# Splitting the last expert's weights on GpSimd, one-pass masks and the value bias on VectorE in a conv, attention and experts kernel

## The chip, the cores and the metric

The kernel runs on all 8 cores of one Trainium2 chip, one image for each core; the weights are the same for all. The time is the device time of the slowest core, in microseconds (us). Each core has TensorE (PE, matmuls), VectorE (DVE), ScalarE (ACT), GpSimd (POOL) and SyncE (SP, which issues transfers), and each takes its own list of instructions in order.

## What is computed

The input is 8 images of 128 channels by 16 x 16 pixels. In short:

```python
x = x + conv_attention(group_norm(x))       # 1x1 and depthwise 3x3 convs, linear attention over 8 heads, silu, 1x1 conv
t = tokens(x)                               # 256 tokens of 128
t = t + window_attention(layer_norm(t))     # 16 window tokens, 240 feature tokens with a band of 17 keys
t = t + experts(layer_norm(t))              # 8 experts, 128 -> 512 -> 128, the best 2 of 8 by a gate
```

The experts, which fill the last 30 us:

```python
weights = softmax(xf @ gate_W + gate_b)
top_w, top_i = top_k(weights, 2)
comb = sum(top_w[..., None] * one_hot(top_i, 8), axis=1)
for e in range(8):
    h = gelu(xf @ W1[e] + b1[e])
    out += comb[:, e, None] * (h @ W2[e] + b2[e])
```

All 8 experts are computed for all tokens and weighted by `comb`, which is zero for six of them.

## The kernel before

Everything of one image stays in on-chip memory: 128 channels as partitions and 256 pixels as columns. The order of work is written out by hand on every engine, with a semaphore for each hand-over. There are three stages: the convolution and its linear attention up to about 25 us, the window attention up to about 41 us, and the experts from there.

**Full precision and split precision.** A plain fp32 matmul is issued as two instructions in the records. In the expert stage each fp32 operand is instead split into a high part (rounded to fp32r, a form that takes one pass) and a low part (the rest), and a product is made of three one-pass matmuls: high x high, low weight x high, high weight x low (`PASSES`). The weights' high parts are made by ScalarE (`high_weights`, L729 to L734) and the low parts by GpSimd (`low_weights`, L882 to L887). There are 16 of these, i = 2e + layer, each 128x512: `w_hi` and `w_ready` count them. ScalarE makes them in its idle times from the convolution on, and the last two, i = 14 and 15 of expert 7, after the gelus of experts 1 and 2 (L847). GpSimd makes its last two after the gate's steps (L914).

**An expert.** `hidden_tile(e, f)` (L621) makes one of four tiles of hidden features in bank f; ScalarE takes the gelu of it (L844), and for tiles 2 and 3 a second gelu that writes the rounded high part (L846); for tiles 0 and 1 VectorE rounds the high part (`high_tiles`, L1113). VectorE makes all low parts (`low_tiles`, L1122). `output_tile(e, f)` (L632) sums the second layer over the four tiles into one of four accumulators, banks 4 to 7. VectorE's `weigh(e)` (L1125 to L1130) adds the bias and multiplies by the weight row of that expert, and GpSimd adds the result to the running sum (L921), VectorE for the last two experts (L1190). TensorE's order is hidden(3), output(2), hidden(4), output(3) and so on (L705 to L710); output(e) needs the accumulator of expert e - 4 weighed (L635). VectorE's order for experts 3 to 7 is high tiles, low tiles, a weighing, low tiles, a weighing, by the table `WEIGHED_AFTER`. `last_output` (L656) makes the eight passes with a high hidden part first and the four with a low one after them; expert 7's low parts come in three pieces (L260).

**The gate.** VectorE, ScalarE and GpSimd make the gate's weights in 18 small steps (`gate_step`) beside experts 0 and 1. TensorE transposes them (L703), ahead of the last tile of expert 1's output; VectorE copies the result to `combT` (L1173); SP stores that to memory and loads it back as four broadcast transfers to all partitions (`share`, L396 to L401), two experts in each. `weigh(0)` waits for the first of them.

**The window attention.** Three masks are put into PSUM by a full-precision matmul with the identity: the band mask into banks 0 (L500) and 1 (L514), the window mask into banks 2 (L518) and 5 (L558). Scores are then added on top. The bias of the value projection is put into bank 7 by two matmuls of a row of ones with the bias (L517), the projection is added (L549), and ScalarE copies the sum to `avn` (L810). The layer norm ahead of it needs the square of the centred image in bank 3: ScalarE makes it (`sq2`, L782), after a table load that follows its silu (L779, L780), then VectorE copies the centred image (`xc2`, L1014). TensorE turns the squares into the variance (L509), ScalarE makes the reciprocal root (`rsqrt`, a log and an exponential), and VectorE multiplies it onto the projections (L1023, L1024) and makes `qwin` (L1027). VectorE's softmax over the band works in two halves: maximum (L1039), sum (L1044), reciprocal (L1049), division (L1053).

## Time and profile before

| | us |
|---|---|
| median of 3 runs | 73.45 (73.4 to 73.57) |
| the profiled execution's own time | 73.17 |
| its span on the slowest core, core 6 | 71.5 |
| spans of cores 0 to 7 | 70.4, 70.2, 71.3, 71.2, 70.6, 70.9, 71.5, 71.3 |
| core 6: TensorE busy | 63.8 (89%) |
| VectorE busy | 45.3 (63%) |
| ScalarE busy | 47.4 (66%) |
| GpSimd busy | 38.2 (53%) |
| granted TensorE clock, mean of core 6 | 1.000 |

The span runs from the first to the last instruction; the time of the execution is 1.7 us longer. Matmuls are pipelined: a record of 0.28 us in a stream whose starts lie 0.12 apart costs 0.12. All times in the text are from the start of core 6's span unless another core is named. PE is TensorE's matmul row and PEld its weight loads; DVE is VectorE, ACT ScalarE, POOL GpSimd, SPq the queue of SyncE's transfers.

### The profile page before, as it was taken

The page shows a single profiled execution, that of the slowest core. Times are in us where ns is not written, and L with a number is a line of the kernel's source. Part 1 is how long each engine was busy: PE and PEld are TensorE (multiplying, and loading weights), DVE is VectorE, ACT ScalarE, POOL GpSimd, SP SyncE. Part 2 cuts the span into 40 slices and gives each one's busy share as a digit, 9 for nine tenths or more (in the row PEclk, how much of TensorE's full clock was granted, in tenths as well). Part 3 has the DMA queues.
Part 4 walks back from the last instruction along what each step waited for, and adds up shares of the span by engine and source line. Part 5 has one row for each costly group of instructions (what it writes and reads, how often), then busy time and mean ns, then how long its engine had stood idle before and what let it go on. Part 6 is the DMA issues. An engine that isn't in the chain of part 4 may idle for free.

```text
span 71.5 us, 1750 instructions; the slowest of 8 cores (70.2 to 71.5 us)
## 1 busy us (share of the span) xinstructions
PE 63.8 (89%) x631; PEld 56.3 (79%) x631; DVE 45.3 (63%) x122; ACT 47.4 (66%) x112; POOL 38.2 (53%) x55
## 2 busy tenths in 40 slices
PE   5999999999969999999999959999878999999900
PEld 5997576999958677787977559997868999999800
DVE  2042116788964255758863087977799598999960
ACT  3404359759669896869358879799591968769100
POOL 3908999995999715002912910077970055649000
PEclk9999999999999999999999999999999999999999
DMA  0947899999950000000000000000016860000002
GB/s 0 227 133 237 302 310 298 306 316 348 330 200 14 0 0 0 5 14 0 0 9 0 0 0 0 0 9 0 0 14 83 247 232 26 5 0 0 0 0 73
DMA packets 2780, 6.67 MB, mean 93 GB/s; under 512 B 450, under 2 KB 979, under 8 KB 2772
## 3 DMA queue, kind: packets, MB, share of 16 engines
q1 hardware_dynamic: 2480, 6.42, 29.4%
q10 hardware_dynamic: 292, 0.15, 0.8%
q8 instruction: 5, 0.08, 0.4%
q14 instruction: 3, 0.02, 0.1%
HBM read 6.43 MB, written 0.14 MB: 92 GB/s over the span
## 4 chain that ended last, share of the span: by engine, by line
PE 66%; DVE 18%; issue 5%; POOL 4%; ACT 3%; DVEq 0%
PE bank L619 9%; PE bank L643 7%; DVE hid_split_lo L1122 7%; PE bank L454 7%; PE bank L423 7%; DVE prod_y L1129 2%; PE bank L589 2%; PE bank L437 2%; PE bank L443 2%; PE bank L530 2%; PE bank L414 1%; DVE hid_split_hi L1113 1%; PE bank L564 1%; PE bank L446 1%; PE bank L447 1%
## 5 line engine op out<-in xcount | busy, mean ns | idle before, releaser
L886 POOL TENSOR_TENSOR w_split_lo<-expert,w_split_hi 128x512 fp32r<-128x512 f32 x16 | 20.5, 1305 | 11.6 <-ACT w_split_hi L734 11.6
L844 ACT ACTIVATE hid<-bank,expert 128x256 f32<-128x256 f32 x32 | 13.5, 477 | 4.7 <-PE bank L619 4.6
L1122 DVE TENSOR_TENSOR hid_split_lo<-hid,hid_split_hi 128x512 fp32r<-128x512 f32 (+1 forms) x19 | 13.8, 749 | 0.2
L619 PE MATMUL bank<-hs_split_hi,w_split_hi 128*128 128x256 f32 x32 | 9.1, 288 | 0.8 <-DVE hs_split_hi L1097 0.8
L921 POOL TENSOR_TENSOR X<-X,prod_y 128x256 f32<-128x256 f32 x6 | 5.7, 951 | 7.2 <-DVE prod_y L1129 6.8
L734 ACT ACTIVATE w_split_hi<-expert 128x512 fp32r<-128x512 f32 x16 | 9.5, 625 | 0.0
L619 PE MATMUL bank<-hs_split_hi,w_split_lo 128*128 128x256 f32 x32 | 8.9, 282 | 0.0
L643 PE MATMUL bank<-hid_split_hi,w_split_hi 128*128 128x256 f32 x28 | 8.2, 291 | 0.7 <-DVE hid_split_lo L1122 0.7
L619 PE MATMUL bank<-hs_split_lo,w_split_hi 128*128 128x256 f32 x32 | 8.8, 285 | 0.0
L643 PE MATMUL bank<-hid_split_lo,w_split_hi 128*128 128x256 f32 x28 | 8.1, 290 | 0.0
L643 PE MATMUL bank<-hid_split_hi,w_split_lo 128*128 128x256 f32 x28 | 7.9, 282 | 0.0
L619 PEld LDWEIGHTS bank<-hs_split_hi,w_split_hi 128*128 128x128 f32 x32 | 6.1, 190 | 1.1 <-POOL w_split_lo L886 1.1
L846 ACT ACTIVATE hid_split_hi<-bank,expert 128x256 fp32r<-128x256 f32 x14 | 6.8, 487 | 0.0
L619 PEld LDWEIGHTS bank<-hs_split_hi,w_split_lo 128*128 128x128 f32 x32 | 6.1, 191 | 0.0
L643 PEld LDWEIGHTS bank<-hid_split_hi,w_split_hi 128*128 128x128 f32 x28 | 5.3, 190 | 1.0 <-POOL w_split_lo L886 0.9
L423 PE MATMUL bank<-const-float32-0.0 128*128 128x256 f32 x20 | 5.3, 442 | 0.8 <-PEq L1219 0.8
L619 PEld LDWEIGHTS bank<-hs_split_lo,w_split_hi 128*128 128x128 f32 x32 | 6.0, 191 | 0.0
L454 PEld LDWEIGHTS bank<-diag,q_side 128*128 128x128 f32 x36 | 5.3, 230 | 0.7 <-POOL diag L877 0.6
L643 PEld LDWEIGHTS bank<-hid_split_lo,w_split_hi 128*128 128x128 f32 x28 | 5.3, 190 | 0.2
L454 PE MATMUL bank<-diag,q_side 128*128 128x128 f32 x36 | 5.4, 316 | 0.0
L643 PEld LDWEIGHTS bank<-hid_split_hi,w_split_lo 128*128 128x128 f32 x28 | 5.3, 191 | 0.0
L1113 DVE CAST hid_split_hi<-hid 128x512 fp32r<-128x512 f32 (+1 forms) x11 | 4.4, 398 | 1.4 <-ACT hid L844 1.4
(252 smaller groups left out, 138.8 us busy)
## 6 DMA issues: line engine op xcount, KB each, us to landing
expert<-in_expert SPq DMA_DIRECT2D x8, 514.5 KB, 11.2
share<-comb_rows SPq DMA_DIRECT2D x4, 256.0 KB, 5.6
con<-in_const SPq DMA_DIRECT2D x1, 342.0 KB, 9.7
attn_w<-in_attn SPq DMA_DIRECT2D x1, 324.0 KB, 8.6
conv_w<-in_conv SPq DMA_DIRECT2D x1, 199.0 KB, 3.7
taps_w<-in_taps ACTq DMA_DIRECT2D x1, 137.0 KB, 2.8
X<-in_x SPq DMA_DIRECT2D x1, 128.0 KB, 2.6
out<-X SPq DMA_DIRECT2D x1, 128.0 KB, 1.8
```

Source lines behind the costliest of these rows:

```text
L423: mm(P[i], zero.broadcast_to([C, C]), zero.broadcast_to([C, PIX]), start=True, stop=True)
L437: mm(P[4], scaled_center[:, :], xs[:, :], start=True, stop=True).then_inc(centered, 1)
L454: t = mm(tile(out, half), neighbours(sides[x], x, y, half), tile(diag[m], 3 * n + y), start=(n == 0 and half == 0 and y == 0), stop=(m == ...
L619: return mm(P[f], tile(w_split[e][0][a], f), hs_split[b][:, :], start=(a, b) == PASSES[0], stop=(a, b) == PASSES[-1])
L643: t = mm(P[FT + e % Y_BANKS], tile(w_split[e][1][a], f), hid_split[e % 2][b][:, f * PIX:(f + 1) * PIX], start=(f == 0 and (a, b) == PASSES ...
L734: S(w_split[e][layer][0][:, :], raw_weight(e, layer), ACT.Copy).then_inc(w_hi, 1)
L844: S(hid[e % 2][:, pixel], P[f], ACT.Gelu, bias=b1(e, f)).then_inc(gelu_done, 1)
L846: S(hid_split[e % 2][0][:, pixel], P[f], ACT.Gelu, bias=b1(e, f)).then_inc(gelu_hi, 1)
L886: G.tensor_tensor(w_split[e][layer][1][:, :], raw_weight(e, layer), w_split[e][layer][0][:, :].bitcast(F32), ALU.subtract).then_inc(w_read ...
L921: G.tensor_tensor(X2[:, :], X2[:, :], prod_y[e % Y_BANKS][:, :], ALU.add).then_inc(added, 1)
L1113: V.tensor_copy(hid_split[e % 2][0][:, part], hid[e % 2][:, part]).then_inc(hid_hi, 1)
L1122: V.tensor_tensor(low, hid[e % 2][:, part], high.bitcast(F32), ALU.subtract).then_inc(hid_lo, 1)
```

## The change

It has these parts:

- Expert 7's weights are split by GpSimd alone, right after `aqs` is ready in the window attention: a rounding copy and a subtraction for the first layer (512 columns) and for half of the second layer (256 columns). ScalarE's `high_weights` 14 and 15 and GpSimd's `low_weights` 14 and 15 go.
- Expert 7's hidden tiles 2 and 3 enter the output as plain fp32 matmuls with the raw weights, so that the rounded gelus and low parts of these tiles go.
- The transpose of the gate's weights moves from before the last tile of expert 1's output to after the first hidden tile of expert 3.
- Masks are rounded once by GpSimd (`masks`, `ident_rounded`) and placed by a one-pass matmul of 256 columns (`place_mask`).
- The bias of the value projection is no longer a matmul: VectorE adds `value_rows`, a broadcast loaded by a fifth transfer on ScalarE's queue, where ScalarE copied before.
- VectorE copies the centred image first and then makes the square itself; TensorE's order there becomes key projection, variance, query projection, local bias.

```diff
-            return {0: singles, NE - 1: [(0, FT // 2)] + singles[FT // 2:]}.get(e, [(0, FT // 2), (FT // 2, FT)])
+            return {0: singles, NE - 1: [(0, FT // 2)]}.get(e, [(0, FT // 2), (FT // 2, FT)])
...
+            def place_mask(dst, name, first):
+
+                at = CONST_AT[name][0] - CONST_AT["bandmask"][0] + first
+                return mm(dst, ident_rounded[:, :], masks[:, at:at + PIX], start=True, stop=True, skip_group_check=True)
...
-            mm(P[0], ident, const("bandmask"), start=True, stop=True)
+            pe.wait_ge(masks_ready, 2)
+            place_mask(P[0], "bandmask", 0)
...
+            pe.wait_ge(xc_ready, 2)
+            mm(P[6], k_w, xc2[:, :], start=True, stop=True).then_inc(k_proj, 1)
+            pe.wait_ge(sq_ready, 2)
+            mm(P[1], mean, sq2[:, :], start=True, stop=True).then_inc(var_ready, 1)
+            mm(P[5], q_w, xc2[:, :], start=True, stop=True).then_inc(q_proj, 1)
             local_bias(0)
             local_bias(NG - 1)
-
-            pe.wait_ge(sq_ready, 2)
-            mm(P[1], mean, sq2[:, :], start=True, stop=True).then_inc(var_ready, 1)
-            pe.wait_ge(xc_ready, 2)
-            mm(P[6], k_w, xc2[:, :], start=True, stop=True).then_inc(k_proj, 1)
-            mm(P[5], q_w, xc2[:, :], start=True, stop=True).then_inc(q_proj, 1)
             pe.wait_ge(log_ready, 2)
-            mm(bank[1][:, 0:(NB - HB) * KB], ident, const("bandmask")[:, 0:(NB - HB) * KB], start=True, stop=True)
-            pe.wait_ge(x1_ready, 2)
-            for k in range(TILES):
-                mm(bank[7][:, k * C:(k + 1) * C], ones[0:1, :], bv[:, :], start=(k == 0), stop=False, skip_group_check=True)
-            mm(P[2], ident, const("wmask"), start=True, stop=False)
+            place_mask(P[1], "bandmask", 0)
+            pe.wait_ge(fold_copied, 1)
+            place_mask(P[2], "wmask", 0)
...
-            mm(bank[5][:, 0:FEA], ident, const("wmask")[:, NW:], start=True, stop=False)
+            place_mask(P[5], "wmask", NW)
...
-                pe.wait_ge(w_ready, 2 * e + 1)
+                if e == NE - 1:
+                    pe.wait_ge(last_ready, 1)
+                else:
+                    pe.wait_ge(w_ready, 2 * e + 1)
...
-                for f in range(FT):
-                    if f < FT // 2:
-                        pe.wait_ge(hid_hi, made_before(high_pieces, e, f) + 1)
-                    else:
-                        pe.wait_ge(gelu_hi, rounded(e, f))
+                for f in range(FT // 2):
+                    pe.wait_ge(hid_hi, made_before(high_pieces, e, f) + 1)
                     for a in range(2):
                         mm(acc, tile(w_split[e][1][a], f), hid_split[e % 2][0][:, f * PIX:(f + 1) * PIX], start=(f == 0 and a == 0), stop=False)
-                for f in range(FT):
+                for f in range(FT // 2, FT):
+                    pe.wait_ge(gelu_done, e * FT + f + 1)
+                    mm(acc, tile(raw_weight(e, 1), f), hid[e % 2][:, f * PIX:(f + 1) * PIX], start=False, stop=False)
+                for f in range(FT // 2):
...
-            for f in range(FT - 1):
-                output_tile(1, f)
-
+            output(1)
+            hidden_tile(3, 0)
             pe.wait_ge(gate_step, GATE_STEPS)
             transpose(bank[7][0:TILES * NE, 0:C], gt["comb"][:, :], ident).then_inc(combT_ready, 1)
-            output_tile(1, FT - 1).then_inc(y_done, 1)
-            for e in range(3, NE):
+            for f in range(1, FT):
+                hidden_tile(3, f)
+            output(2)
+            for e in range(4, NE):
...
+            act.dma_start(value_rows[:, :], bv_d.partition_broadcast(C)).then_inc(value_rows_in, 16)
...
-            act.wait_ge(centered, 2)
-            S(sq2[:, :], P[3], ACT.Square).then_inc(sq_ready, 1)
...
-            act.wait_ge(v_proj, 1)
-            S(avn[:, :], P[7], ACT.Copy).then_inc(avn_ready, 1)
...
-                    if e > 0 and f >= FT // 2:
+                    if 0 < e < NE - 1 and f >= FT // 2:
                         S(hid_split[e % 2][0][:, pixel], P[f], ACT.Gelu, bias=b1(e, f)).then_inc(gelu_hi, 1)
-                    if e in (1, 2) and f == FT - 1:
-                        high_weights(13 + e, 14 + e)
...
+            G.tensor_copy(ident_rounded[:, :], ident).then_inc(masks_ready, 1)
+            first_mask = CONST_AT["bandmask"][0]
+            G.tensor_copy(masks[:, :], con[:, first_mask:first_mask + 2 * PIX + NW]).then_inc(masks_ready, 1)
             low_weights(2, 10)
             pool.wait_ge(aqs_ready, 1)
+            pool.wait_ge(expert_in[NE - 1], 16)
+            for layer, columns in ((0, FF), (1, FF // 2)):
+                high, low = (t[:, 0:columns] for t in w_split[NE - 1][layer])
+                G.tensor_copy(high, raw_weight(NE - 1, layer)[:, 0:columns]).then_inc(last_hi, 1)
+                pool.wait_ge(last_hi, layer + 1)
+                G.tensor_tensor(low, raw_weight(NE - 1, layer)[:, 0:columns], high.bitcast(F32), ALU.subtract).then_inc(last_ready, 1)
             low_weights(10, 2 * NE - 2)
...
-
-            low_weights(2 * NE - 2, 2 * NE)
...
-            dve.wait_ge(sq_ready, 2)
+            dve.wait_ge(centered, 2)
             V.tensor_copy(xc2[:, :], P[3]).then_inc(xc_ready, 1)
+            dve.wait_ge(xc_ready, 2)
+            V.tensor_tensor(sq2[:, :], P[3], xc2[:, :], ALU.mult).then_inc(sq_ready, 1)
...
             V.reciprocal(prec[:, :], psum[:, :]).then_inc(pw_rec, 1)
+            dve.wait_ge(value_rows_in, 16)
+            dve.wait_ge(v_proj, 1)
+            V.tensor_tensor(avn[:, :].rearrange("p (k c) -> p k c", c=C), P[7].rearrange("p (k c) -> p k c", c=C),
+                            value_rows[:, :].unsqueeze(1).broadcast_to([C, TILES, C]), ALU.add).then_inc(avn_ready, 1)
             local_sum(0)
```

## Rows read from the trace of the kernel before

**Rows 1.** The page, part 4: shares of the chain that ended last.

```profile
PE 66%; DVE 18%; issue 5%; POOL 4%; ACT 3%; DVEq 0%
```

**Rows 2.** The chain in order of time: start us, us, what.

```profile
26.60 0.43 PE bank L511 x2
...
54.88 1.44 PE bank L619 x12
```

**Rows 3.** Timeline, 49 to 55 us: start, us, engine, line, operation [idle before].

```profile
49.57 0.28 PE L643 MATMUL bank<-hid_split_lo,w_split_hi 128*128 128x256 f32 x1
...
49.96 0.33 POOL L911 TENSOR_TENSOR gate_comb<-gate_hot,gate_share 128x16 f32<-128x16 f32 x1 [0.28 <-DVE gate_share L1170]
...
50.25 2.98 POOL L886 TENSOR_TENSOR w_split_lo<-expert,w_split_hi 128x512 fp32r<-128x512 f32 x2
...
50.34 0.28 PE L703 MATMUL bank<-ident,gate_comb 128*16 128x128 f32 x1 [0.50 <-POOL gate_comb L911]
...
50.87 2.91 DVE L1122 TENSOR_TENSOR hid_split_lo<-hid,hid_split_hi 128x512 fp32r<-128x512 f32 x2
...
53.93 0.35 PE L643 MATMUL bank<-hid_split_hi,w_split_hi 128*128 128x256 f32 x1 [0.75 <-DVE hid_split_lo L1122]
...
54.71 0.28 PE L619 MATMUL bank<-hs_split_hi,w_split_hi 128*128 128x256 f32 x1
```

**Rows 4.** Timeline of VectorE, low parts of expert 3, GpSimd idle.

```profile
54.15 1.29 DVE L1122 TENSOR_TENSOR hid_split_lo<-hid,hid_split_hi 128x512 fp32r<-128x512 f32 x2
```

**Rows 5.** SyncE's queue in the timeline, and the tile share: issue to landing.

```profile
52.34 1.76 SPq L400 DMA_DIRECT2D share<-comb_rows  x4
...
DMA to landing us min/median/max: 5.0/5.6/6.1
```

**Rows 6.** Timeline of VectorE, experts 4 to 7.

```profile
57.36 0.48 DVE L1129 SCALAR_TENSOR_TENSOR prod_y<-bank,expert,share 128x256 f32<-128x256 f32 x1
...
58.36 0.48 DVE L1129 SCALAR_TENSOR_TENSOR prod_y<-bank,expert,share 128x256 f32<-128x256 f32 x1
59.11 0.43 DVE L1113 CAST hid_split_hi<-hid 128x512 fp32r<-128x512 f32 x1 [0.27 <-ACT hid L844]
...
64.61 0.47 DVE L1129 SCALAR_TENSOR_TENSOR prod_y<-bank,expert,share 128x256 f32<-128x256 f32 x1
65.01 0.57 DVE L1113 CAST hid_split_hi<-hid 128x512 fp32r<-128x512 f32 x1
65.61 1.78 DVE L1122 TENSOR_TENSOR hid_split_lo<-hid,hid_split_hi 128x512 fp32r<-128x512 f32 x3
...
68.23 0.48 DVE L1129 SCALAR_TENSOR_TENSOR prod_y<-bank,expert,share 128x256 f32<-128x256 f32 x1
```

**Rows 7.** Core 1, timeline of VectorE; then core 4, tile share.

```profile
56.31 0.48 DVE L1129 SCALAR_TENSOR_TENSOR prod_y<-bank,expert,share 128x256 f32<-128x256 f32 x1 [0.22 <-DMA share<-comb_rows]
...
DMA to landing us min/median/max: 4.4/4.8/5.1
```

**Rows 8.** Timeline of the window attention, 25 to 35 us.

```profile
25.40 0.38 ACT L782 ACTIVATE sq<-bank 128x256 f32<-128x256 f32 x1
...
28.26 0.34 DVE L1027 SCALAR_TENSOR_TENSOR qwin<-aq,conv_w,con 128x128 f32<-128x128 f32 x1
...
28.94 0.59 PE L522 MATMUL bank<-ak_raw,qwin 128*128 128x256 f32 x2
...
32.03 0.42 DVE L1044 TENSOR_REDUCE lsum<-bank 128x8 f32<-128x256 f32 x1 [0.81 <-ACT bank L804]
...
32.72 0.42 DVE L1053 TENSOR_TENSOR sl<-bank,lrec 128x256 f32<-128x256 f32 x1
...
33.46 0.38 PE L414 MATMUL bank<-ident,sl 128*128 128x128 f32 x2
33.47 2.52 POOL L886 TENSOR_TENSOR w_split_lo<-expert,w_split_hi 128x512 fp32r<-128x512 f32 x2 [5.64 <-ACT w_split_hi L734]
...
34.11 0.39 DVE L1053 TENSOR_TENSOR sl<-bank,lrec 128x224 f32<-128x224 f32 x1
```

More of the change, by code:

```diff
@@ L124, in hybrid_kernel @@
         gate_b = sb("gate_b", C, NE)
+        value_rows = sb("value_rows", C, C)
         expert = [sb(f"expert{e}", C, EXPERT_COLS) for e in range(NE)]
@@ L149, in hybrid_kernel @@
         eps = sb("eps", C, 1)
+        ident_rounded, masks = sb("ident_rounded", C, C, dtype=F32R), sb("masks", C, 2 * PIX + NW, dtype=F32R)
         parbias = sb("parbias", C, 2)
@@ L504, in _ @@
             mm(P[7], conv_out_wt, silu[:, :], start=True, stop=True).then_inc(conv_done, 1)
+            pe.wait_ge(xc_ready, 2)
[3 more added lines that the diff above has]
+            mm(P[5], q_w, xc2[:, :], start=True, stop=True).then_inc(q_proj, 1)
             local_bias(0)
             local_bias(NG - 1)
[L508 to L518 removed]
+            pe.wait_ge(log_ready, 2)
+            place_mask(P[1], "bandmask", 0)
+            pe.wait_ge(fold_copied, 1)
+            place_mask(P[2], "wmask", 0)
             pe.wait_ge(ak_raw_ready, 1)
             pe.wait_ge(qwin_ready, 1)
[L522 removed]
+            mm(P[2], qwin[:, :], ak_raw[:, :], start=False, stop=True, skip_group_check=True).then_inc(sw_ready, 1)
             def score_blocks(half, first, last):
@@ L547, in _ @@
             shift_scores(0)
+            pe.wait_ge(x1_ready, 2)
             for k in range(TILES):
-                t = mm(bank[7][:, k * C:(k + 1) * C], tile(hn, k), av_w, start=False, stop=True, skip_group_check=True)
+                t = mm(bank[7][:, k * C:(k + 1) * C], tile(hn, k), av_w, start=True, stop=True)
             t.then_inc(v_proj, 1)
@@ L570, in _ @@
             pe.wait_ge(owm_ready, 1)
-            mm(bank[5][:, 0:FEA], owm[:, :], aqs[:, :], start=False, stop=True).then_inc(ws_ready, 1)
+            mm(bank[5][:, 0:FEA], owm[:, :], aqs[:, :], start=False, stop=True, skip_group_check=True).then_inc(ws_ready, 1)
             window_values(NG // 2, NG).then_inc(vw_proj, 1)
@@ L658, in last_output @@
                 acc = P[FT + e % Y_BANKS]
-                pe.wait_ge(w_ready, 2 * e + 2)
+                pe.wait_ge(last_ready, 2)
                 pe.wait_ge(weighted, e - Y_BANKS + 1)
-                for f in range(FT):
-                    if f < FT // 2:
-                        pe.wait_ge(hid_hi, made_before(high_pieces, e, f) + 1)
-                    else:
-                        pe.wait_ge(gelu_hi, rounded(e, f))
+                for f in range(FT // 2):
+                    pe.wait_ge(hid_hi, made_before(high_pieces, e, f) + 1)
                     for a in range(2):
                         mm(acc, tile(w_split[e][1][a], f), hid_split[e % 2][0][:, f * PIX:(f + 1) * PIX], start=(f == 0 and a == 0), stop=False)
-                for f in range(FT):
+                for f in range(FT // 2, FT):
+                    pe.wait_ge(gelu_done, e * FT + f + 1)
+                    mm(acc, tile(raw_weight(e, 1), f), hid[e % 2][:, f * PIX:(f + 1) * PIX], start=False, stop=False)
+                for f in range(FT // 2):
                     pe.wait_ge(hid_lo, made_before(low_pieces, e, f) + 1)
-                    t = mm(acc, tile(w_split[e][1][0], f), hid_split[e % 2][1][:, f * PIX:(f + 1) * PIX], start=False, stop=(f == FT - 1))
+                    t = mm(acc, tile(w_split[e][1][0], f), hid_split[e % 2][1][:, f * PIX:(f + 1) * PIX], start=False, stop=(f == FT // 2 - 1))
                 t.then_inc(y_done, 1)
```

8 lines of the change are left out of this document (4 added, 4 removed).

## The prediction

> **What bounds the kernel now.** I read the chain that ended last first: TensorE has two thirds of it, but VectorE 18% [rows 1]. So I went to the timeline of the expert stage, where the reader is to see two holes in TensorE's even beat of one matmul each 0.12 us (12 take 1.44, [rows 2]). The last matmul before the first hole starts at 49.57, so the next could at 49.69; the transpose of the gate's weights comes at 50.34, held by GpSimd's last gate step, which ends at 50.29. The second hole ends at 53.93, held by VectorE's low parts of expert 2: two subtractions take 2.91 us while GpSimd splits expert 7's weights (2.98 us) [rows 3]. With GpSimd quiet, two take 1.29 [rows 4]. From 49.69 to the first matmul of expert 4 at 54.71 there are 27 matmuls (3.24) and the transpose (0.11); the rest of 5.02, **1.67 us, is stall**.
>
> Then I looked at what else ticks in this stage. The gate's weights go out to memory and come back as four broadcasts, the first issued at 52.34 and landing at least 5.0 us later [rows 5]: at 57.34. VectorE's first weighing, which needs it, starts at 57.36 [rows 6]. On core 1 the trace names this wait outright, 0.22 us on the share transfer [rows 7]. After that VectorE has one idle of 0.27 (ahead of 59.11) and then runs solid to the last expert [rows 6]. So TensorE is late by its holes, but transfer plus VectorE stand right behind it.
>
> **The change, part by part.** All times are those of core 6, the slowest.
>
> *Start.* One more transfer of 64 KB on ScalarE's queue; ScalarE issues it ahead of a wait for TensorE's group statistics, which hides it, and VectorE wants the rows only at 32 us. 0; bound +0.2 if it pushes the image's landing.
>
> *GpSimd's mask copies* (128x128 and 128x528), between two weight subtractions at about 14.9. GpSimd's 128x512 subtraction, with two inputs, costs 1.26 [rows 8], so together at most 1.6; its next needed weight is due at 41.8 and TensorE wants the masks at 23.7. 0. What is queued behind are eight subtractions, and GpSimd stands idle 5.64 us ahead of 33.47 [rows 8], which takes it up.
>
> *Conv to attention.* ScalarE's square of the centred image had to wait for a table load and came at 25.40 to 25.78 [rows 8]; VectorE now copies (0.42) and then squares (0.42) as soon as the centred image stands, at about 24.95 by the chain (an estimate): 24.95 + 0.42 + 0.04 + 0.42 = 25.83. The same moment, so the variance and all behind it stay put: 0 (bounds -0.06 and +0.15). The projections cost what they did, only in another order, under ScalarE's log and exponential.
>
> *Masks and value bias on TensorE.* A full-precision 256-column matmul takes 0.43, a one-pass one 0.12 [rows 2]. Four masks and the two-tile bias (0.64) save some 1.8 us of TensorE, nearly all of it in waits. What shows: the window scores follow qwin, ready at 28.60 [rows 8]; they ended at 29.53, now 28.66 + 0.70 = 29.36. Gain 0.17 up to the exponentials.
>
> *Value rows on VectorE.* The addition (0.42, but 0.34 to the next start, as from one such instruction to another out of PSUM) stands ahead of the first half's sum, reciprocal and division. The sum began at 32.03 and the division ran 32.72 to 33.14 [rows 8]. The value projection is ready about when the sum's input is, so with the 0.17 gained: value rows 31.92, sum 32.26, division 32.95 to 33.37. TensorE, which began that transpose's matmuls at 33.46 behind a mask [rows 8], now finds the mask short but the division late, ends it at 33.88 instead of 33.84, and from there runs as before. So gain and loss cancel: 0, bounds -0.15 and +0.4.
>
> *Expert 7's split, in GpSimd's idle.* Copy 128x512, subtraction 128x512 (1.26), the same on 128x256: between 2.7 (copies at half a subtraction) and 3.8 (at a whole one) from 29.4, done by 33.2, before 33.47. Does it slow VectorE there? The division of 224 columns out of PSUM took 0.39 at 34.11 with GpSimd busy, against 0.42 for 256 with it idle [rows 8]; so 0. The Trainium skill (SBUF — State Buffer, "Who interferes with whom") says that a VectorE instruction with two SBUF inputs contends with a GpSimd instruction reading SBUF, and that one with at most one does not. By that rule the trace agrees: 2.91 against 1.29 on one side, 0.39 on the other.
>
> *Expert stage.* Moving the transpose behind the next expert's first tile fills the first hole: 49.69 + 6 x 0.12 = 50.41 for it, 0.07 later than now. With no subtraction on GpSimd VectorE makes both low parts by 52.2, and TensorE wants the first at 51.6: about 0.1 stall is left. So expert 4 starts near 53.16, **1.55 us earlier**.
>
> *Where that goes.* VectorE would then reach its first weighing at about 55.7. But the transfer starts from the transpose, which gains nothing: 57.34 + 0.07. **VectorE takes a new wait of 1.6 us on the share transfer.** Behind it in VectorE's queue are expert 4's second low half and all later rounds; TensorE waits at the output of expert 4, which needs that accumulator weighed (57.48 now possible, 57.95 got). From there VectorE is the bound: the steps from 57.36 to 65.01 stay, less the idle: the gap from 58.36 to 59.11 shrinks from 0.75 to the 0.40 of the same pair at 64.61 to 65.01 [rows 6], so -0.35, and +0.07 for the transpose. Expert 7's high half starts at 64.73 and ends at 65.30.
>
> *Tail.* Last output now: six one-pass matmuls and two full-precision ones, 6 x 0.12 + 2 x 0.43 = 1.58, in place of twelve with waits. From 65.36: 66.94, drained 67.10. VectorE meanwhile makes one low half, weighs and adds expert 6, ready by 67.1 (before, its two single low tiles ran to 67.39 and pushed the last weighing to 68.23 [rows 6]). Last weighing at 67.15: **1.08 earlier**. The rest (addition and store) is as before.
>
> Sum: -1.08 + 0 (start, masks, attention). The profiled execution took 73.17, so 72.09 for one like it; the median of the runs shown is 73.45, 0.28 above, which gives **72.4 us**.
>
> **Rivals.**
> *R1, the transfer lands sooner.* On core 4 the four took 4.4 to 5.1 us [rows 7]. If the first takes 4.4, 0.6 of the new wait falls away, all of it gained: 71.8. For: core 4's least is 4.4. Against: it is one of the fast cores, and on core 6 the least is 5.0 [rows 5].
> *R2, the attention stage pays.* VectorE's addition and its dependants shift by 0.42 with no gain before, TensorE's transpose waits: +0.4, 72.8. For: on VectorE the first half's division has only some 0.1 us to spare. Against: the 0.17.
> *R3, nothing is left.* The first broadcast takes as long as this core's slowest, 6.1 [rows 5]: +1.1, 73.5. Against: no core's first shows it.
> *R4, slower.* GpSimd's new burst at 29.4 to 33.2 slows VectorE as it does in the expert stage, by 2.91 / 1.29 = 2.3. Negmax, local maximum, value rows, sum, reciprocal and division (five of some 0.42 and one short) are 2.3 us of the chain; +3.0 gives 75.4. It decides from +47% on these instructions. Against: the two divisions above. The skill's same section adds that copies, casts and tensor_scalar may also hold the shared pair exclusively; of those there is next to none in this window.
> *R5, the change does not do what it says:* were TensorE's stall still there at 53.9 (low parts late by another cause), only the tail would gain, 0.7 at most: 72.75; it counts with R2.
>
> **How the numbers follow.** Forecast 0.60; R1 0.15; R2 with R5 0.12; R3 0.06; R4 0.07. A measurement of this kernel can tell about 0.2% (0.15 us) from no change. Faster: 0.60 + 0.15 + 0.12 = 0.87; same 0.06; slower 0.07. Range: from R1 and the attention bound (71.6) to R2 with a little of the start's bound (73.0); this leaves R3, R4 and the ends of R1 out, under 2 in 10.
>
> **What would show it.** In the changed profile: no hole of over 0.2 us on TensorE from 49 to 54; VectorE's first weighing held for 1.2 to 1.8 us by the share transfer; expert 4's output late by 0.4 to 0.5; the two low parts of expert 2 near 1.3; expert 7's last weighing 1.1 us earlier; division of the first half ending at 33.3 to 33.5. Wrong if the share lands under 4.6 us after its issue, if VectorE's instructions at 30 to 33 lengthen, or if TensorE and not VectorE is last at expert 7.

## The result and the profile after

| | before | after |
|---|---|---|
| median of 4 runs, us | 73.46 (73.40 to 73.57) | 75.70 (75.41 to 77.78) |
| the profiled execution, us | 73.17 | 75.41 |
| its longest span, us | 71.5 (core 6) | 73.6 (cores 5 and 7) |
| ratio after / before | | 1.022, 95% interval 1.013 to 1.032 |

The change makes the kernel slower: 75.70 us where 72.4 was forecast, 2.2 us above the kernel before by the medians and 1.6 by the ratio. In four of its six runs, the profiled one among them, one or more cores fall so far behind at a lower granted clock that the run counts as slow; the ratio is taken from the other two (75.51, and 74.69, which is not among the table's four), and in these too the longest core has a lower clock (0.977 and 0.930). So the effect is read below from one core's rows, from the cores whose clock stayed at 1.000, and from kernels that differ in one transfer alone.

The page of after (core 7): the span, the granted clock and the memory traffic in 40 slices of 1.84 us, the queue of ScalarE's transfers, the chain that ended last, and issue to landing of the loads (last column, median us).

```profile
span 73.6 us, 1730 instructions; the slowest of 8 cores (70.5 to 73.6 us)
...
PEclk9999999999998569999999999999999999999999
...
GB/s 1 256 143 198 290 143 201 274 280 289 338 286 210 51 7 0 0 0 18 0 0 0 9 0 0 0 0 0 9 0 4 196 333 46 9 0 0 0 0 71
...
q10 hardware_dynamic: 436, 0.21, 2.3%
...
PE 56%; DMA 21%; DVE 8%; ACT 5%; SPq 4%; issue 2%; DVEq 0%
...
expert<-in_expert SPq DMA_DIRECT2D x8, 514.5 KB, 16.0
...
con<-in_const SPq DMA_DIRECT2D x1, 342.0 KB, 14.1
```

Three things are new. The chain has a DMA part of 21%, where before there was none [rows 1]. The traffic dips in the slices between 9 and 13 us (143 and 201 GB/s; the same slices of before have 310 and 298). And each expert's weights take 16.0 us from issue to landing, where the page of before has 11.2; the constants take 14.1 instead of 9.7. It is not this core alone: over the eight cores the median landing of an expert's weights is 12.9 to 16.0 us, before 10.8 to 13.0, and seven of the eight are above every core of before. Behind SyncE's issues, the chain in order of time now begins with that load (start us, us, what; core 7):

```profile
3.92 15.68 DMA expert<-in_expert
19.62 1.15 ACT w_split_hi L746 x2
```

ScalarE's timeline on core 7 shows who waits for that landing (start us, us, engine, line, operation, in brackets the idle time before it and what ended it):

```profile
19.62 1.15 ACT L746 ACTIVATE w_split_hi<-expert 128x512 fp32r<-128x512 f32 x2 [2.82 <-DMA expert<-in_expert]
...
20.97 0.49 ACT L781 ACTIVATE ek<-k,negkmax 128x256 f32<-128x256 f32 x1
...
23.42 0.38 ACT L786 ACTIVATE vT<-bank 128x256 f32<-128x256 f32 x1 [0.41 <-PE bank L481]
...
27.49 0.38 ACT L791 ACTIVATE silu<-bank 128x256 f32<-128x256 f32 x1 [1.74 <-PE bank L507]
```

The rounding of an expert's weights, work meant to fill idle time, stands ahead of the convolution stage's own steps in ScalarE's list. When it waits 2.82 us for its weights, the exponential `ek` waits behind it, and TensorE behind that. The same two steps on core 7 of the kernel before:

```profile
21.01 0.38 ACT L774 ACTIVATE vT<-bank 128x256 f32<-128x256 f32 x1 [0.57 <-PE bank L473]
...
23.52 0.39 ACT L779 ACTIVATE silu<-bank 128x256 f32<-128x256 f32 x1 [0.19 <-PE bank L499]
```

So `vT` is 2.41 late, and `silu` 3.97: another 1.56 us go between the two. The windows of the same core say where (stretch, its length, then busy time and count of PE, PEld, DVE, ACT and POOL, granted clock, DMA share, GB/s):

```profile
10.00:12.00 2.00, 2.00 (x6) 1.22 (x5) 0.49 (x2) 1.71 (x4) 2.00 (x4) 1.00 0.93 142
...
20.00:22.00 2.00, 0.39 (x2) 0.20 (x2) 0.90 (x3) 1.97 (x6) 2.00 (x3) 1.00 0.85 296
22.00:24.00 2.00, 1.37 (x9) 1.14 (x9) 1.35 (x5) 1.57 (x5) 2.00 (x2) 0.89 0.53 208
24.00:26.00 2.00, 2.00 (x11) 1.97 (x10) 0.42 (x2) 1.74 (x2) 1.82 (x3) 0.50 0.12 47
26.00:28.00 2.00, 1.57 (x8) 1.25 (x8) 0.43 (x1) 0.49 (x2) 1.09 (x1) 0.76 0.01 2
```

TensorE was busy for 0.39 us from 20 to 22, then its granted clock fell to 0.50 (the level of 1.2 GHz) and came back after 26. Before, core 7 has 1.00 in all of these. What the clock costs is seen beside core 6 of after, whose clock stayed at 1.000. The same nine groups of matmuls, from the transpose of `v_part` (L481) to the product of `qc` and `context` that `silu` waits for (L507), on core 6 and then on core 7:

```profile
21.18 0.71 PE L481 MATMUL bank<-ident,v_part 128*128 128x128 f32 x4 [0.63 <-DVE v_part L1003]
...
23.72 0.68 PE L507 MATMUL bank<-qc,context 128*128 128x256 f32 x2
```

```profile
22.68 0.71 PE L481 MATMUL bank<-ident,v_part 128*128 128x128 f32 x4 [0.63 <-DVE v_part L1003]
...
26.60 0.85 PE L507 MATMUL bank<-qc,context 128*128 128x256 f32 x2
```

From the first start to the last it is 2.54 us on core 6 and 3.92 on core 7, and the last group takes 0.17 longer there; that is 1.55 of the 1.56.

The first row of the windows shows the transfers: from 10 to 12 us the DMA engines are 93% busy and move 142 GB/s. The same row of core 7 before:

```profile
10.00:12.00 2.00, 2.00 (x5) 1.11 (x5) 0.43 (x1) 1.52 (x4) 2.00 (x3) 1.00 1.00 321
```

The engines are not idle, they are slow.

The rest of the kernel is faster. Each stage is cut at three instructions: the last `silu` of the convolution, the first product `aq` of the window attention, `hs_split_hi` ahead of the experts, and the last addition to X. VectorE's rows for the last two, with the tail between (core 7):

```profile
45.13 0.43 DVE L1116 TENSOR_TENSOR hs_split_hi<-bank,rstd 128x256 fp32r<-128x256 f32 x1 [3.02 <-ACT rstd L739]
...
54.79 1.27 DVE L1141 TENSOR_TENSOR hid_split_lo<-hid,hid_split_hi 128x512 fp32r<-128x512 f32 x2
...
59.69 0.48 DVE L1148 SCALAR_TENSOR_TENSOR prod_y<-bank,expert,share 128x256 f32<-128x256 f32 x1
...
70.45 0.48 DVE L1148 SCALAR_TENSOR_TENSOR prod_y<-bank,expert,share 128x256 f32<-128x256 f32 x1 [0.42 <-PE bank L680]
71.04 0.42 DVE L1209 TENSOR_TENSOR X<-X,prod_y 128x256 f32<-128x256 f32 x1
```

| stage, us | before, core 7 | after, core 7 | difference |
|---|---|---|---|
| start to `silu` | 23.52 | 27.49 | +3.97 |
| `silu` to `aq` | 3.89 | 3.86 | -0.03 |
| `aq` to `hs_split_hi` | 13.66 | 13.78 | +0.12 |
| `hs_split_hi` to the last addition | 27.58 | 25.91 | -1.67 |

The sum is +2.39; the two longest spans differ by 2.1, as core 6 was before the slowest by 0.2. Core 6 of after, with `silu` at 24.44, has its last addition at 68.02, earlier than the 68.81 of before. So the expert stage of core 7 gives more than was forecast, and the start, costed at nothing, takes it all and more.

### The profile page after: what moved, and what is told of

The parts are those of the page before. It is cut to its first block, busy times and chain, and to the rows that moved or that the text cites. A ratio compares the mean times of both kernels' runs of the same rounds, so it can differ in the third digit from the quotient of the medians.

```text
span 73.6 us, 1730 instructions; the slowest of 8 cores (70.5 to 73.6 us)
## 1 busy us (share of the span) xinstructions
PE 64.0 (87%) x621; PEld 56.3 (76%) x621; DVE 43.7 (59%) x122; ACT 45.3 (62%) x106; POOL 39.1 (53%) x59
## 4 chain that ended last, share of the span: by engine, by line
PE 56%; DMA 21%; DVE 8%; ACT 5%; SPq 4%; issue 2%; DVEq 0%
DMA expert<-in_expert 21%; PE bank L626 16%; PE bank L653 15%; PE bank L596 2%; PE bank L417 2%; PE bank L536 2%; ACT w_split_hi L746 2%; ACT rstd L737 1%; PE bank L571 1%; SPq L396 1%; PE bank L677 1%; PE bank L491 1%; ACT rstd L739 1%; PE bank L487 1%; SPq L395 1%
## 5 line engine op out<-in xcount | busy, mean ns | idle before, releaser
L892 POOL TENSOR_TENSOR w_split_lo<-expert,w_split_hi 128x512 fp32r<-128x512 f32 x14 | 17.4, 1268 | 7.2 <-ACT w_split_hi L746 7.2
L852 ACT ACTIVATE hid<-bank,expert 128x256 f32<-128x256 f32 x32 | 13.5, 475 | 4.0 <-PE bank L626 3.1
L1141 DVE TENSOR_TENSOR hid_split_lo<-hid,hid_split_hi 128x512 fp32r<-128x512 f32 (+1 forms) x17 | 11.5, 692 | 0.2
L746 ACT ACTIVATE w_split_hi<-expert 128x512 fp32r<-128x512 f32 x14 | 8.3, 620 | 2.9 <-DMA expert<-in_expert 2.8
L854 ACT ACTIVATE hid_split_hi<-bank,expert 128x256 fp32r<-128x256 f32 x12 | 5.8, 484 | 0.0
L431 PEld LDWEIGHTS bank<-const-float32-0.0 128*128 128x128 f32 x20 | 4.6, 331 | 0.8 <-issue 0.8
## 6 DMA issues: line engine op xcount, KB each, us to landing
expert<-in_expert SPq DMA_DIRECT2D x8, 514.5 KB, 16.0
con<-in_const SPq DMA_DIRECT2D x1, 342.0 KB, 14.1
```

The lines of the kernel that those rows point to most:

```text
L431: mm(P[i], zero.broadcast_to([C, C]), zero.broadcast_to([C, PIX]), start=True, stop=True)
L746: S(w_split[e][layer][0][:, :], raw_weight(e, layer), ACT.Copy).then_inc(w_hi, 1)
L852: S(hid[e % 2][:, pixel], P[f], ACT.Gelu, bias=b1(e, f)).then_inc(gelu_done, 1)
L854: S(hid_split[e % 2][0][:, pixel], P[f], ACT.Gelu, bias=b1(e, f)).then_inc(gelu_hi, 1)
L892: G.tensor_tensor(w_split[e][layer][1][:, :], raw_weight(e, layer), w_split[e][layer][0][:, :].bitcast(F32), ALU.subtract).then_inc(w_read ...
L1141: V.tensor_tensor(low, hid[e % 2][:, part], high.bitcast(F32), ALU.subtract).then_inc(hid_lo, 1)
```

## The experiments

The theory after this reading: `value_rows` is one row of 512 bytes in memory, read 128 times by each core while the eight expert loads stream, and that slows them. Rivals: one more transfer of 64 KB in that place does it, whatever it reads; the start of the kernel was merely unlucky in these runs; or one of the other parts is behind it.

### The broadcast behind the loads

```diff
-            act.dma_start(value_rows[:, :], bv_d.partition_broadcast(C)).then_inc(value_rows_in, 16)
...
+            sp.dma_start(value_rows[:, :], bv_d.partition_broadcast(C)).then_inc(value_rows_in, 16)
             sp.wait_ge(combT_copied, 1)
```

The kernel after, with that one transfer issued by SyncE behind its eight expert loads.

> The changed kernel with one line moved: the broadcast of the value rows is issued on SyncE's queue behind all eight expert loads, not as the fifth transfer of ScalarE's queue. T1 (the broadcast, in flight beside the loads, delays them, and that is the whole loss): expert loads land again at a median of 11.2 to 11.8 us, ScalarE waits for no load, the first weighing waits 1.2 to 1.6 us for the share transfer, and the time is 72.0 to 72.8, a ratio of 0.98 to 0.99 to the kernel before. T2 (the attention stage or the moved split costs it): the loads are restored and the time stays at 75 or above.

Measured: 71.82 us, ratio 0.981 (0.977 to 0.984). The page has the loads back at their old pace, and VectorE's timeline on its slowest core, core 4, shows the rest of the change as it was meant:

```profile
expert<-in_expert SPq DMA_DIRECT2D x8, 514.5 KB, 11.3
```

```profile
31.77 0.42 DVE L1078 TENSOR_TENSOR avn<-bank,value_rows 128x256 f32<-128x256 f32 x1 [0.92 <-PE bank L557]
32.11 0.41 DVE L1059 TENSOR_REDUCE lsum<-bank 128x8 f32<-128x256 f32 x1
```

The transfer lands 15.1 us after its issue, still ahead of 31.77, when it is wanted: `avn` waits for TensorE, not for it. So one line of the change costs 75.70 against 71.82, and the place of this transfer decides the sign of the whole. Two things came out beside what was expected: the time is 0.2 us under the range of 72.0 to 72.8, and the first weighing waits 0.93 us at most for the share, not 1.2 to 1.6.

### The broadcast alone, and the same bytes from other rows

Both are the kernel before with a fifth transfer of 64 KB on ScalarE's queue; VectorE waits for it ahead of its first local sum and nothing reads it. The second takes 128 different rows of the constants.

```diff
+            act.dma_start(value_rows[:, :], bv_d.partition_broadcast(C)).then_inc(value_rows_in, 16)
```

```diff
+            act.dma_start(value_rows[:, :], const_d[:, 0:C]).then_inc(value_rows_in, 16)
```

> The kernel before, with the broadcast of the value rows added at the place where the change has it; VectorE waits for it ahead of its first sum of the window attention, and nothing else uses it. T1: the loads land 3 to 5 us later (expert median 14 to 16), the time is 75 to 78, on some cores ScalarE waits 1 to 4 us for an expert load. T2: the time stays within 0.3 of 73.45.

> As the one before, but the 128 pieces of 512 bytes come from 128 different rows of the constants instead of 128 times from one row. T1a (one row of memory read by all partitions of all cores is what holds the engines up): the loads land as in the kernel before, time 73.3 to 73.8. T1b (64 KB in small pieces on a second queue hold them up, wherever they come from): expert median 14 to 16 us again and a time of 75 or more.

Measured: 77.19 us, ratio 1.053 (1.048 to 1.059), for the broadcast, with every one of its five runs (76.12 to 79.28) above every one of the kernel before (72.95 to 73.65); 73.28 us, ratio 1.000 (0.997 to 1.003), for the other rows. The page of the first (core 5), then of the second (core 1), with the same columns as above:

```profile
PEclk9999658999985799999999999999999999999996
...
GB/s 4 260 129 226 285 69 188 285 300 314 327 288 217 44 0 0 0 9 9 0 0 9 0 0 0 0 0 9 0 4 44 227 145 156 4 0 0 0 0 70
...
q10 hardware_dynamic: 436, 0.21, 2.1%
...
expert<-in_expert SPq DMA_DIRECT2D x8, 514.5 KB, 15.7
...
value_rows<-in_bv ACTq DMA_DIRECT2D x1, 64.0 KB, 12.2
```

```profile
GB/s 0 222 194 137 251 325 292 338 335 335 340 246 32 0 0 0 5 14 0 0 9 0 0 0 0 0 9 0 0 5 87 258 240 9 5 0 0 0 0 73
...
q10 hardware_dynamic: 436, 0.21, 1.2%
...
expert<-in_expert SPq DMA_DIRECT2D x8, 514.5 KB, 11.8
```

Both queues carry 436 packets and 0.21 MB, where before it is 292 and 0.15 MB: 128 packets of 512 bytes more, and 16 smaller ones. The dip to 69 GB/s in the sixth slice is there in the first alone. Over all eight cores:

| over the cores | before | other rows | one row |
|---|---|---|---|
| traffic from 9 to 13 us, GB/s | 274 to 319 | 256 to 323 | 110 to 159 on seven, 343 on core 0 |
| ScalarE's queue, share of the DMA engines' time | 0.7 to 0.9% | 1.1 to 1.3% | 1.1 to 3.8% |
| median landing of a load, us | 10.8 to 13.0 | 11.1 to 13.4 | 11.4 to 15.7 |

The size of the packets is not it: it is the same in both. The Trainium skill (DMA: Bandwidth & Descriptors, "Specifications") gives 512 bytes as the least transfer that runs at line rate; that the loads keep their pace beside 128 such packets from different rows is in line with it, but no run here shows the rate of such a packet by itself. This settles it against the rival of one more transfer, and against that of other parts of the change, of which neither kernel has any. It was not luck either, as the same place with other rows gives 73.13 to 73.37 in four runs.

### How many copies are enough

The kernel after, its transfer in place, but from a copy of the bias repeated in memory: 128 times, and 8 times, each copy read by 16 partitions.

```diff
-            act.dma_start(value_rows[:, :], bv_d.partition_broadcast(C)).then_inc(value_rows_in, 16)
+            act.dma_start(value_rows[:, :], bv_rows_d).then_inc(value_rows_in, 16)
```

```diff
-            act.dma_start(value_rows[:, :], bv_d.partition_broadcast(C)).then_inc(value_rows_in, 16)
+            act.dma_start(value_rows[:, :], bass.AP(tensor=bv_rows_d.tensor, offset=bv_rows_d.offset, ap=[[C, 8], [0, C // 8], [1, C]])).then_inc(value_rows_in, 16)
```

> The changed kernel whole, with the transfer of the value rows at its place on ScalarE's queue, but reading 128 copies of the bias laid out row by row in memory in place of one row 128 times. If reading one row over and over is the loss, the loads land as in the kernel before and the time is that of the run with the transfer behind the loads: ratio 0.978 to 0.985. If not, 1.02 or more, as the changed kernel.

> As the one before, with 8 copies, each read by 16 partitions. If the loss grows with the reads of one row, most of it is gone (expert loads at a median of 11 to 13 us, ratio 0.98 to 1.00). If any shared row does it, 1.02 or more.

Measured: 71.96 us, ratio 0.984 (0.980 to 0.988), for 128 copies; for eight 73.99 us, the median of ten runs from 72.18 to 75.91, and ratio 0.992 (0.987 to 0.997), which rests on three of them (72.18 to 73.16). The landing of the loads on the slowest core of each, core 2 and core 3:

```profile
expert<-in_expert SPq DMA_DIRECT2D x8, 514.5 KB, 11.9
```

```profile
expert<-in_expert SPq DMA_DIRECT2D x8, 514.5 KB, 13.5
```

Over the cores the median landing is 10.6 to 12.1 us with 128 copies, 11.2 to 13.7 with eight, and 12.9 to 16.0 with one. ScalarE's wait for expert weights is 0.2 at most in the first, and up to 2.6 in the second, whose core 3 has its `silu` at 27.00. Between 9 and 13 us the traffic is back with eight copies too (255 to 309 GB/s, against 124 to 191 on seven cores of after), but one core still waits 2.6 us for a load. So the price falls with the reads of each row, and eight copies are not yet enough: the two intervals just overlap, but the three runs behind the ratio of eight all lie above the three behind that of 128 (71.77 to 72.09).

### The value bias as before

The kernel after without `value_rows`: the row of ones times the bias (L517 before) and ScalarE's copy to `avn` are back.

```diff
-            act.dma_start(value_rows[:, :], bv_d.partition_broadcast(C)).then_inc(value_rows_in, 16)
...
+            for k in range(TILES):
+                mm(bank[7][:, k * C:(k + 1) * C], ones[0:1, :], bv[:, :], start=(k == 0), stop=False, skip_group_check=True)
...
-            V.tensor_tensor(avn[:, :].rearrange("p (k c) -> p k c", c=C), P[7].rearrange("p (k c) -> p k c", c=C),
-                            value_rows[:, :].unsqueeze(1).broadcast_to([C, TILES, C]), ALU.add).then_inc(avn_ready, 1)
...
+            S(avn[:, :], P[7], ACT.Copy).then_inc(avn_ready, 1)
```

> The changed kernel without the value rows: the bias enters by two matmuls of ones with the bias, and ScalarE copies the sum, as before; all other parts of the change stay. T1: 72.0 to 72.8, and no more than 0.3 from the run with the transfer behind the loads. T2: if VectorE's addition is the cost, this one is faster than that run by 0.4 or more.

> The changed kernel with the bias as a matmul once more, beside the others on one chip: ratio 0.972 to 0.980, 0.2 to 0.5 us under the run with 128 copies, because the attention stage (first product with the reciprocal root to the high part of the normed rows) takes 13.33 here and 13.78 with VectorE's addition.

Measured: 71.59 us, ratio 0.976 (0.972 to 0.981), and in a second group of runs 71.72, ratio 0.982 (0.979 to 0.984). From `aq` to `hs_split_hi` it takes 13.34 us on the slowest core, against 13.78 with the value rows: VectorE's addition costs 0.44. Beside the kernel with 128 copies, in the same group of runs, the difference of the medians is 0.24 us, within what the intervals allow, and the second ratio lies just above the 0.972 to 0.980 that was expected; the start differs by 2 us between the cores of one kernel (`silu` from 21.35 to 23.52 here) and can cover such a gain. This version has the lowest ratio here, though its interval overlaps that of the kernel with the broadcast behind the loads; it beats both kernels.

### The gate's bias behind the loads too

The same kernel with `gate_b`, another broadcast (32 bytes to each partition), moved behind the loads.

```diff
-            act.dma_start(gate_b[:, :], gate_b_d.partition_broadcast(C)).then_inc(gate_b_in, 16)
...
+            sp.dma_start(gate_b[:, :], gate_b_d.partition_broadcast(C)).then_inc(gate_b_in, 16)
```

> The changed kernel with the bias as a matmul, and with the broadcast of the gate's bias (one row of 32 bytes to 128 partitions, which the kernel before already has beside its loads) moved behind the loads on SyncE's queue. If that small broadcast holds the loads up as the value rows did, their median landing falls below 10.9 us, or the first stage ends sooner, and this run is 0.2 or more below the next. If 32 bytes are too few for it, the two agree within their intervals.

Measured: 71.54 us, ratio 0.978 (0.974 to 0.983); the median landing of an expert is 11.3 to 12.9 us over the cores, against 10.9 to 12.8 without the move. The medians differ by 0.18 us, under the 0.2 that was to count as an effect, and the landings are no shorter: a row of 32 bytes read 128 times beside the same loads costs nothing that shows.

### The transpose alone, and the last expert alone

The kernel before with one part of the change each: the transpose of the gate's weights moved behind expert 3's first tile; or expert 7's weights split by GpSimd in the attention stage and its last two tiles in plain fp32.

```diff
-            for f in range(FT - 1):
-                output_tile(1, f)
-
+            output(1)
+            hidden_tile(3, 0)
             pe.wait_ge(gate_step, GATE_STEPS)
             transpose(bank[7][0:TILES * NE, 0:C], gt["comb"][:, :], ident).then_inc(combT_ready, 1)
...
```

```diff
-            return {0: singles, NE - 1: [(0, FT // 2)] + singles[FT // 2:]}
+            return {0: singles, NE - 1: [(0, FT // 2)]}
...
-            low_weights(2 * NE - 2, 2 * NE)
```

> The kernel before with only the transpose of the gate's weights moved behind the first hidden tile of expert 3. TensorE's first hole (some 0.6 us at 49.7) closes, but VectorE's low parts of expert 2 still share their time with GpSimd's subtractions and end at 53.8. If those low parts hold TensorE next, the second hole grows by what the first loses: ratio 0.995 to 1.003. If the first hole is a gain of its own, 0.990 to 0.993.

> The kernel before with only the last expert's part: split by GpSimd behind aqs, tiles 2 and 3 of its hidden layer as plain fp32. By my prediction's steps: the two low parts of expert 2 fall from 2.9 to 1.3 us, TensorE's second hole closes, VectorE then waits for the share transfer for about 0.5 to 0.9 us, the tail gains 0.7, and the whole 0.9 to 1.3 us: ratio 0.982 to 0.988. If GpSimd's burst at 29 to 33 us slowed VectorE in the attention stage, its sums and divisions there lengthen beyond 0.45 and the ratio is 0.995 or more.

Measured: 73.16 us, ratio 0.999 (0.997 to 1.002), for the transpose; 72.06 us, ratio 0.982 (0.979 to 0.985), for the last expert. TensorE and VectorE of the first, core 1:

```profile
52.23 0.36 PE L643 MATMUL bank<-hid_split_hi,w_split_hi 128*128 128x256 f32 x1 [0.49 <-DVE hid_split_lo L1123]
53.91 0.35 PE L643 MATMUL bank<-hid_split_hi,w_split_hi 128*128 128x256 f32 x1 [0.74 <-DVE hid_split_lo L1123]
```

```profile
50.91 2.86 DVE L1123 TENSOR_TENSOR hid_split_lo<-hid,hid_split_hi 128x512 fp32r<-128x512 f32 x2
```

The hole ahead of the transpose is gone, and a new one of 0.49 stands at 52.23, ahead of the one that was there [rows 3]: both are the two slow low parts (2.86 us). What TensorE wins in front it loses behind. In the second kernel the same two take 1.27, and VectorE ends in front of TensorE at the last weighing (core 2):

```profile
51.06 1.27 DVE L1128 TENSOR_TENSOR hid_split_lo<-hid,hid_split_hi 128x512 fp32r<-128x512 f32 x2
...
67.29 0.48 DVE L1135 SCALAR_TENSOR_TENSOR prod_y<-bank,expert,share 128x256 f32<-128x256 f32 x1 [0.41 <-PE bank L674]
```

The expert stage takes 26.44 us with the last expert's part alone, 27.56 with the transpose alone (27.56 and 27.58 before), and 25.9 with both and no share wait. So the transpose is worth nothing by itself and 0.5 us once GpSimd's subtractions are out of its way, as the difference of these stages has it; no run has these two parts and nothing else. The wait for the share, expected at 0.5 to 0.9 us in the second kernel, is 0.16 to 0.41 on three of its cores and absent on the others.

### The masks alone

The kernel before with the one-pass masks alone: `place_mask` and GpSimd's two rounding copies, as in the diff ahead of the prediction.

> The kernel before with only the four masks as rounded one-pass matmuls. My reading: TensorE waits in those places for VectorE and ScalarE, so 1.2 us less of TensorE work gives 0 to 0.3: ratio 0.996 to 1.001. If TensorE bounds the attention stage, 0.985 to 0.990.

Measured: 72.94 us, ratio 0.995 (0.992 to 0.998). From `aq` to `hs_split_hi` it takes 13.34 us instead of 13.66: -0.32. The gain is at the upper end of what was expected, 0 to 0.3, and the ratio just under the 0.996 to 1.001 given for it.

### The share there early

The kernel with the broadcast behind the loads, and its four `share` tiles loaded from the constants at 27 us. It leaves out that the gate's weights reach the output: what is multiplied in is constants.

```diff
-            for k in range(NE // 2):
-                sp.dma_start(share[:, 2 * k * PIX:2 * (k + 1) * PIX],
-                             comb_d[2 * k:2 * (k + 1)].rearrange("e t -> (e t)").partition_broadcast(C)).then_inc(share_in[k], 16)
...
+            sp.wait_ge(x1_ready, 2)
+            sp.wait_ge(q_proj, 1)
+            for k in range(NE // 2):
+                sp.dma_start(share[:, 2 * k * PIX:2 * (k + 1) * PIX],
+                             const_d[:, 0:2 * PIX]).then_inc(share_in[k], 16)
```

> The changed kernel with the value rows behind the loads, and with the four share tiles loaded at 27 us from the constants instead of from the stored gate weights: it leaves out the weighting by the gate, and no VectorE instruction of the expert stage waits for a transfer. If the share transfer is what bounds the changed kernel there: no wait ahead of the first weighing, TensorE without a hole at expert 4's output, 0.3 to 0.8 us under the run with the rows behind the loads, ratio 0.970 to 0.977. If it is hidden anyway: ratio 0.979 to 0.983 as there.

Measured: 71.62 us, ratio 0.977 (0.974 to 0.981): between what the two theories expected, and its interval reaches into both. The stages tell more. Without the wait the expert stage takes 25.9 to 26.0 us; with the broadcast behind the loads core 4, which waited 0.93 us for the share, takes 26.24. A wait of 0.93 at VectorE's first weighing costs 0.3 at the end. Without it the last weighing waits 0.41 for TensorE; with it that wait is gone, so part of it only took the place of the other. The cores of all kernels with the whole of the expert part agree: with waits up to 0.63 us the stage takes 25.9, with 0.93 it takes 26.24, with 1.22 26.54 and with 1.50 26.79, so that only what a wait has above some 0.6 us is paid.

## Why the prediction was wrong

**The step that failed is *Start*,** in the words of the prediction "One more transfer of 64 KB on ScalarE's queue; ScalarE issues it ahead of a wait for TensorE's group statistics, which hides it, and VectorE wants the rows only at 32 us. 0; bound +0.2". It counted the issue and the moment at which the rows are wanted, and both hold (the issue takes 0.45, `avn` never waits for the rows). It did not ask what the transfer does to the others in flight, and called it a transfer of 64 KB where it is one row read 128 times by each core. On core 7 the term is +3.97: 2.4 us of ScalarE's wait, behind which the convolution stage stands, and 1.6 us between `vT` and `silu`, where the clock stood at 0.50 for a part. Over the eight cores `silu` starts at 23.66 to 27.49, where before it is 22.41 to 23.70. That the broadcast is the cause is shown in three ways (it alone on the kernel before; other rows; behind the loads). The first 24 us had no row ahead of the prediction: no landing time of the expert loads, and not ScalarE's roundings of weights that stand between the steps of its own stage. The range ended at 73.0 because the bound of this term, +0.2, was for a later landing of the image alone; a stall of ScalarE behind a late load had no term at all.

**No rival had it.** The one on the slower side, GpSimd slowing VectorE in the attention stage, did not come; that its 75.4 lies near the measured 75.70 is chance. VectorE's and GpSimd's timelines of after on core 7:

```profile
33.22 0.42 DVE L1071 TENSOR_REDUCE negmax<-bank 128x1 f32<-128x256 f32 x1
...
35.78 0.42 DVE L1078 TENSOR_TENSOR avn<-bank,value_rows 128x256 f32<-128x256 f32 x1 [0.92 <-PE bank L556]
36.12 0.41 DVE L1059 TENSOR_REDUCE lsum<-bank 128x8 f32<-128x256 f32 x1
```

```profile
33.17 0.61 POOL L906 CAST w_split_hi<-expert 128x512 fp32r<-128x512 f32 x1 [1.83 <-DVE aqs L1048]
33.86 1.28 POOL L908 TENSOR_TENSOR w_split_lo<-expert,w_split_hi 128x512 fp32r<-128x512 f32 x1
35.09 0.40 POOL L906 CAST w_split_hi<-expert 128x256 fp32r<-128x256 f32 x1
35.56 0.72 POOL L908 TENSOR_TENSOR w_split_lo<-expert,w_split_hi 128x256 fp32r<-128x256 f32 x1
```

The burst is 3.0 us of work, within the forecast 2.7 to 3.8 (by its own terms the lower end is 1.5 x 1.26 + 0.75 x 1.26 = 2.8, not 2.7), and beside it the maximum, the value rows and the sum take 0.41 to 0.42, what such an instruction takes with GpSimd idle [rows 8].

**Conv to attention** was costed at 0 and is -0.03. **Masks and value rows** were forecast to cancel at 0.17 each. They do nearly (+0.12 together), but both terms are larger: -0.32 for the masks alone and +0.44 for the value rows. The bounds, -0.15 and +0.4, hold the sum.

**The expert stage** was forecast at -1.08 with a share wait of 1.6. It came to -0.78 on core 0 of after (26.79 us, wait 1.50), to -1.32 on core 4 of the kernel with the broadcast behind the loads, with a wait of 0.93, and to -1.67 on core 7 of after, with none. The mechanism was right; the landing of the share and the length of VectorE's chain behind it set the size. The steps:
- The holes close. On core 7 the transpose starts at 54.27 in an even beat, and the low parts of expert 2 take 1.27 (1.29 at [rows 4], 2.91 at [rows 3]).
- The new wait on the share is there, on cores 0 to 3, the least late ones. On core 0 of after VectorE's row and then TensorE's are

```profile
57.88 0.48 DVE L1148 SCALAR_TENSOR_TENSOR prod_y<-bank,expert,share 128x256 f32<-128x256 f32 x1 [1.50 <-DMA share<-comb_rows]
```

```profile
57.91 0.28 PE L626 MATMUL bank<-hs_split_lo,w_split_hi 128*128 128x256 f32 x1
58.47 0.36 PE L653 MATMUL bank<-hid_split_hi,w_split_hi 128*128 128x256 f32 x1 [0.27 <-issue]
```

  with 1.50 where 1.6 was forecast. In the beat of 0.12 the next matmul could start at 58.03, so the output of expert 4 is 0.44 late, where 0.4 to 0.5 was forecast. Cores 1 to 3 wait 1.22 to 1.33.
- VectorE's chain behind that wait was sized too short. From the first weighing to the last it takes 10.06 us on core 0 (57.88 to the row below), where the forecast had 9.72 (57.43 to 67.15): the high part behind the first pair of weighings takes 0.58 us and not 0.43, and from expert 7's high part (65.33) to the last weighing it is 2.61 and not 2.42. These 0.34 account for a gain of 0.78 in place of 1.08.

```profile
67.94 0.48 DVE L1148 SCALAR_TENSOR_TENSOR prod_y<-bank,expert,share 128x256 f32<-128x256 f32 x1
```

- Where the share lands sooner, less is lost. It takes at least 3.1 us on core 7, 3.7 on core 4, 5.0 on core 0; the forecast took 5.0 for all [rows 5], and the rival of an earlier landing had 4.4 [rows 7], which counted as a sign against the forecast and came on cores 4 to 7. Core 7 has no wait at all. Why the late cores get it sooner was not tested; it is only seen that core 7 issues its transfers 3.4 us behind core 0 (56.3 against 52.9).
- The tail depends on that too. Where VectorE waited 0.93 us or more for the share it is the last, as forecast; on core 7 the last weighing waits 0.42 for TensorE (L680, the end of `last_output`), which the prediction had named as a sign against itself.

With the broadcast out of the loads' way, the profiled execution is 71.71, 1.46 below the 73.17 of before; forecast was 1.08. What the prediction said of the change's aim stands in kind, with the gain of the expert stage between 0.3 less and 0.6 more than forecast; what it said of the start does not.

## What to carry to other kernels

A transfer's price is not its bytes: ask how often one row of memory is read and what streams beside it, and put such a broadcast behind the loads that matter, or store the row as many times as it is read. Filling work in an engine's list (here the rounding of weights) makes that engine's own stage depend on the load it fills with: name what is queued behind it and how many us early each load lands, before a change touches any queue. Two causes that stall the same engine in a row hide each other: the transpose's move was worth nothing until the slow low parts were gone, and 0.5 us after.

## What the hardware showed

- 128 packets of 512 bytes that all read one row, beside eight loads of 514.5 KB, raise the median landing of a load from 11.2 to 15.7 us; with 128 different rows it is 11.8, and in the changed kernel 13.5 with 16 reads of each row and 11.9 with one read of each, on the slowest cores. During the dip the DMA engines are as busy as ever (93% at 142 GB/s against 100% at 321). Why a row that is read over and over is slow was not shown, nor whether the eight cores, which all read the same one, disturb each other, nor why core 0 of the kernel with the broadcast alone kept 343 GB/s.
- A row of 32 bytes broadcast in the same place shows nothing (landing 11.3 to 12.9 us moved, 10.9 to 12.8 in place).
- On core 7 TensorE's granted clock fell to 0.50 after a stretch of 2 us with 0.39 us of work, and a delay of 2.4 us became 4.0 in the end. On the cores of after where TensorE had stood idle 2.98, 2.06 and 2.16 us ahead of the transpose of `ek` (cores 4, 5 and 7) it is 3.92 to 4.03 us from L481 to L507; on cores 0 and 6, with 0.42 and 1.05 us, it is 2.54.
- GpSimd's rounding copy of 128x512 takes 0.61 us, half of its two-input subtraction of the same size (1.28).
